# Block 1's matmuls over fifteen score pairs of slot 0, and a new order of VectorE and ScalarE in slot 2

### Which function is being tuned?

```python
x = x + attn(layernorm(x))            # x: (16, 2048, 1024) f32
x = x + ffn(layernorm(x))

def attn(x):                          # H = 8 heads over regroupings of the rows
    q = (x @ Mq).reshape(B, 8, 2048, 64)
    k = (x @ Mk).reshape(B, 8, 2048, 64)
    v = (x @ Mv).reshape(B, 8, 2048, 128)
    w = softmax(einsum('bhik,bhjk->bhij', q, k) * 0.125, axis=2)   # over i
    return einsum('bhij,bhjv->bhiv', w, v).reshape(B, 2048, 1024)

def ffn(x):                           # main product plus a gated low-rank path
    base = x @ W.T
    proj = l2norm(x @ Wp.T + bp)                       # 256 wide
    lw = softmax(proj @ l2norm(sim) * exp(min(temp, ..)))  # 4 experts
    ret = lw at its argmax, 0 elsewhere
    return base + sum_e ret[e] * (x @ Wd[e].T) @ Wu[e].T   # ranks 1, 2, 4, 8
```

### Which lines change?

On TensorE, slot 0 handed out block 1's matmuls (and U0 to U3) in twelve groups of eight, one behind each of the score pairs 1 to 12, and the preparation in pairs 12 to 15. Now the 96 units stand in pairs 1 to 15, six or seven to a pair; the preparation of the logits' weights stands in pairs 7 to 14, one part each, its bias in pair 14, and the token means of block 2 come behind pair 11 instead of pair 9. ScalarE's first norm of block 2 moves from behind 20 exponentials of slot 0 to behind 24. In slot 2 VectorE does the first logits before, not behind, the last four norm slices of block 4, and ScalarE runs one exponential more before its squares, norms and gates.

```diff
--- before.py
+++ after.py
@@ -780,14 +780,15 @@
                     else:
                         values(t, u - 4, first=n8, count=1)
 
-            def first_blocks(i):
-
-                if i < 4:
-                    next_block(0, 8 * i, 8)
-                elif i < 8:
-                    values(0, (0, 2, 1, 3)[i - 4], 0, "U")
-                else:
-                    next_block(0, 8 * (i - 4), 8)
+            def first_blocks(first, end):
+
+                for n in range(first, end):
+                    if n < 32:
+                        next_block(0, n, 1)
+                    elif n < 64:
+                        values(0, (0, 2, 1, 3)[n // 8 - 4], 0, "U", n % 8, 1)
+                    else:
+                        next_block(0, n - 32, 1)
 
             def slot(t):
                 scores(t, 0)
@@ -852,13 +853,13 @@
                 scores(0, pair)
                 if pair == 0:
                     queries(-1, 1)
-                if 1 <= pair < 13:
-                    first_blocks(pair - 1)
-                if pair == 9:
+                if pair:
+                    first_blocks((32 * pair - 32) // 5, 32 * pair // 5)
+                if pair == 11:
                     first_means(0)
-                if pair >= 12:
-                    prep_logits(2 * pair - 24, 2)
-                if pair == 15:
+                if 7 <= pair < 15:
+                    prep_logits(pair - 7, 1)
+                if pair == 14:
                     prep_bias()
 
 
@@ -1455,8 +1456,8 @@
             first_apply(t + 2, 0)
             add_attention(t, 0)
             values(t, 3)
+            logits(t, 0)
             first_apply(t + 2, 1)
-            logits(t, 0)
             logits(t, 1)
             winner(t)
             gate_down(t)
@@ -1669,9 +1670,9 @@
 
             exps(0, 0, 2)
             queries(-1, 1)
-            exps(0, 2, 18)
+            exps(0, 2, 22)
             first_norm(2)
-            exps(0, 20, 12)
+            exps(0, 24, 8)
             exps(1, 0, 24)
             first_norm(3)
             exps(1, 24, 8)
@@ -1685,15 +1686,15 @@
             second_norm(t)
             exps(t, 10, 5)
             first_norm(t + 2)
-            exps(t, 15, 4)
+            exps(t, 15, 5)
             squares(t, 0)
-            exps(t, 19, 2)
+            exps(t, 20, 2)
             squares(t, 1)
-            exps(t, 21, 1)
+            exps(t, 22, 1)
             norms(t)
-            exps(t, 22, 2)
+            exps(t, 23, 2)
             gates(t)
-            exps(t, 24, 8)
+            exps(t, 25, 7)
 
             for t in range(3, NBLK - 1):
                 exps(t, 0, 6)
```

### Where does the old version spend its time?

One profiled execution on the slowest core, in us unless ns is written; L12 is line 12 of the kernel. 1 busy time (PEld: TensorE's weight loads), 2 busy tenths in 40 slices (PEclk: granted clock), 3 DMA queues, 4 the chain that ended last, 5 costly groups with the idle time before them and its releaser, 6 DMA issues.

```text
span 844.6 us, 17290 instructions; the slowest of 8 cores (839.4 to 844.6 us)
## 1 busy us (share of the span) xinstructions
PE 814.6 (96%) x5190; PEld 436.1 (52%) x5190; DVE 508.8 (60%) x1128; ACT 616.3 (73%) x1291; POOL 203.1 (24%) x166
## 2 busy tenths in 40 slices
PE   3899999899999999999999999999999999999998
PEld 3545444454645555464555546455554645554556
DVE  4553476565665666566566656656665665446576
ACT  3686887677787777778777777777777777778821
POOL 0000131312323041232304123230412323052430
PEclk9997999999999999999999999999999999999999
DMA  8757230130302213030221303022131301203012
GB/s 241 165 153 170 55 113 2 50 114 16 121 28 92 73 50 113 27 133 6 97 66 52 113 25 139 1 100 64 51 113 43 122 1 51 64 1 151 10 42 100
DMA packets 13319, 66.05 MB, mean 78 GB/s; under 512 B 1968, under 2 KB 3504, under 8 KB 6320
## 3 DMA queue, kind: packets, MB, share of 16 engines
q1 hardware_dynamic: 11472, 59.89, 20.4%
q0 software_dynamic: 1760, 5.08, 3.8%
HBM read 49.33 MB, written 16.78 MB: 78 GB/s over the span
## 4 chain that ended last, share of the span: by engine, by line
PE 90%; DVE 3%; issue 2%; DMA 2%; ACT 2%; SPq 0%; DVEq 0%; ACTq 0%
PE ps_x L558 16%; PE ps_o L598 14%; PE ps_m L575 13%; PE ps_m L699 13%; PE ps_o L600 12%; PE ps_m L669 7%; PE ps_m L651 6%; PE ps_m L633 3%; DMA s_x<-xn 2%; PE ps_m L704 2%; PE ps_m L615 1%; ACT s_E L1548 1%; PE ps_o L749 1%; DVE s_h1g L1165 1%; PE ps_m L718 0%
## 5 line engine op out<-in xcount | busy, mean ns | idle before, releaser
L1548 ACT ACTIVATE s_E<-ps_x 128x1024 bf16<-128x1024 f32 x512 | 520.8, 1022 | 166.1 <-PE ps_x L560 164.9
L598 PE MATMUL ps_o<-s_E,s_vs 128*128 128x512 bf16 x512 | 196.0, 383 | 0.9 <-DVE s_vs L1041 0.9
L600 PE MATMUL ps_o<-s_E,s_vs 128*128 128x512 bf16 x512 | 194.8, 380 | 0.0
L575 PE MATMUL ps_m<-s_wv,s_h1T 128*128 128x512 bf16 x512 | 122.0, 380 | 0.4 <-DVE s_vr L1021 0.3
L699 PE MATMUL ps_m<-s_h,s_wwt 128*128 128x256 bf16 x960 | 121.5, 273 | 0.1
L482 POOL TENSOR_TENSOR s_xsq<-s_x 128x1024 f32<-128x1024 f32 x15 | 28.4, 1893 | 375.8 <-DVE s_x L1229 375.8
L699 PEld LDWEIGHTS ps_m<-s_h,s_wwt 128*128 128x128 bf16 x960 | 90.3, 98 | 26.2 <-issue 13.5
L558 PE MATMUL ps_x<-s_qn,s_ks 64*128 64x512 bf16 x256 | 97.1, 379 | 6.5 <-ACT s_E L1548 6.0
L1548 ACT ACTIVATION_READ_ACCUMULATOR s_E<-ps_x 128x1 f32 x512 | 102.3, 200 | 0.0
L558 PE MATMUL ps_x<-s_qn,s_kn 64*128 64x512 bf16 x256 | 99.8, 390 | 2.0 <-ACT s_qn L1613 1.3
L560 PE MATMUL ps_x<-s_qn,s_ks 64*128 64x512 bf16 x256 | 99.8, 390 | 0.0
(11 more groups left out here) (144 smaller groups left out, 1024.1 us busy)
## 6 DMA issues: line engine op xcount, KB each, us to landing
s_x<-xt SPq DMA_DIRECT2D x15, 1024.0 KB, 6.7
y<-s_x SPq DMA_DIRECT2D x15, 1024.0 KB, 4.0
s_xg<-xn SPq DMA_DIRECT2D x14, 1024.0 KB, 6.0
s_ks<-s_kn SPq DMA_DIRECT2D x30, 128.0 KB, 4.6
s_wwt<-wk SPq DMA_DIRECT2D x2, 1024.0 KB, 12.0
s_E<-wq SPq DMA_DIRECT2D x2, 1024.0 KB, 19.9
s_wv<-wv POOLq DMA_DIRECT2D x2, 1024.0 KB, 13.3
s_wwt<-wwt POOLq DMA_DIRECT2D x1, 2048.0 KB, 19.5
```

Source lines behind the costliest of these rows:

```text
L575: mm = e.matmul(out[:], h1T[b % 2][:, d, tt * 128:(tt + 1) * 128], wv[:, s * 4096 + d * 512:s * 4096 + (d + 1) * 512], start=(d == 0), sto ...
L598: e.matmul(ps_o[:, 0:512], w, et[:, 0:512], start=(i % 16 == 0), stop=(i % 16 == 15))
L600: e.matmul(ps_o[:, 512:1024], w, et[:, 512:1024], start=(i % 16 == 0), stop=(i % 16 == 15)).then_inc(p_o, 1)
L1548: e.activation(etile(g), ps_x[g % 2][:], AF.Exp, bias=0.0, scale=SCALE, accum_out=spart[b % 2][:, i:i + 1]).then_inc(a_e, 1)
```

### How fast was the old version?

| | us |
|---|---|
| median of 3 runs | 848.11 (847.97 to 954.65) |
| the profiled execution, its own time | 846.23 |
| span of its slowest core | 844.6 (cores 839.4 to 844.6) |
| TensorE matmul busy | 814.6 (96%) |
| ScalarE busy | 616.3 (73%) |
| VectorE busy | 508.8 (60%) |
| GpSimd busy | 203.1 (24%) |
| mean granted TensorE clock of the cores | 0.990 to 0.996 of full speed |

### Did it help?

About level: a run takes 0.20% more time than it did.

| | before | after |
|---|---|---|
| median, us | 846.91 (21 runs) | 848.62 (21 runs) |
| the profiled execution's own time | 846.23 | 849.78 |
| span of the slowest core | 844.6 | 848.1 |
| spans of all cores | 839.4 to 844.6 | 840.4 to 848.1 |

The ratio is 1.0020 (95% interval 1.0012 to 1.0027): 1.7 us slower, clear of the noise and far from 2%. (The highest times of both kernels, above 880 us, are disturbed runs that the ratio leaves out.)

The account below looks back on a forecast made before the run. The prediction took TensorE to bound nearly the whole span, 814.6 of 844.6 us busy. It summed 848.1 - 3 (slot 2) + 3.2 (slot 0) + about 0.5 (clock) = 848.8 us, range 845.0 to 852.0.

Parts of the forecast that it names:

- Slot 2 gives about 3 us: Slot 2: with logits first, TensorE's 2.96 us wait and most of the slow stretch go, about 4 us; net about 3 less.
- The price named for the gates: Slot 2: the gates' exponentials stand behind one more large exponential (1.02 us); gate matmuls wait about 1.2 us for them.
- Pairs 1 to 6 get about 2 us shorter: Slot 0: matmuls move from pairs that TensorE bounds into pairs 13 to 15, shortening pairs 1 to 6 by about 2 us.
- All cores wait 1.7 us for the logits' weights: Slot 0, pair 7: preparatory logits start near 50.5 us, their weights come near 52.2 us, a wait of 1.7 us.
- V0's copy ahead of the variance costs about 2.4 us on TensorE, about 1 us before: Slot 0: V0's copy waits for pair 12; ScalarE's norm and next exponential come late, about 2.4 us against about 1.
- V3's copy and the transposes hold up block 2's keys: Slot 0's end: V3 ends with pair 15; its copy (0.69 us) and both transposes (2.36 us) then precede block 2's keys.
- The terms as listed: Slot 0: about 2 us gained against three new waits; keys start near 79.9 instead of 76.72 us, 3.2 us later.
- About 0.5 us for the clock: Whole sum: some of the waits bring a slow stretch of their own, about 0.5 us added.
- The prediction's way to a faster kernel: Weights land in time, the three waits come short, slot 0 gains its 2 us, slot 2's gain stands: about 843 us.

### Why was the prediction right in time and direction, and where a step of it missed?

**The main cause.** The change made the kernel 1.7 us slower (848.62 against 846.91 us, ratio 1.0020) because VectorE's unchanged instruction order in slot 0 does not fit TensorE's new one, and the waits that follow cost more than the gain of slot 2. The tiles V0 to V3 are block 1's values. With the new spread of matmuls V0 and V3 are finished later, and their copies stand ahead of the variance of block 2 and ahead of its transposes in VectorE's list, though neither needs them. ScalarE then waits 2.60 us in front of an exponential, TensorE 0.95 and 0.61 us behind that (0.40 for the second on core 7) and 2.78 us for block 2's keys, and on every core its clock falls behind one or more of the new waits, to 0.62 to 0.84 of full speed in the lowest stretch of 8 us. With only these two orders mended, and the same spread, the kernel took 842.12 us (ratio 0.9938): the loss turned into a gain of 5.2 us. With the transposes alone put first it was 845.75 us (0.9986), 2.9 of the 6.9 us, which by itself is more than the loss; the other 4.0 come with the variance. That was not run alone, so the 4.0 us are a difference of two kernels.

Not all of it is new. The transposes cost nothing before: on the slowest core they were done at 69.78 us, 6.9 us ahead of the keys. But the variance stood behind V0's copy in the kernel before as well, where ScalarE waited 1.5 us and TensorE 0.43 and 0.61 us on every core. How much of the 4.0 us the kernel before would have gained by that move is open, as it was not run with it.

**Point by point.**

- *Slot 2 gives about 3 us.* Right. From the first statistics matmul of slot 2 to the last of the program the cores took 690.3 to 690.5 us instead of 693.4 to 693.6 (one core 691.9), and slot 2's part alone gave 845.01 us, a ratio of 0.9967, 2.8 us. The price named for the gates, one more exponential ahead of theirs, is there: 0.93 us of wait against 1.2 forecast, and 0.58 us for a score bank that was not forecast.
- *Pairs 1 to 6 get about 2 us shorter.* Right in kind, but less: pair 7 starts 16.1 us after the second queries of block 0 on core 0, and 17.4 us after them on a core of the kernel before whose queries ran as fast (core 6), which is 1.3 us. TensorE waits in these pairs for ScalarE's exponentials, 0.61, 0.41 and 0.43 us on core 6 of the changed kernel.
- *All cores wait 1.7 us for the logits' weights.* This step failed. Five of eight cores did not wait at all and one waited 0.27 us; the other two waited 2.39 and 3.01 us. The landing time differs from core to core (7.0 to 11.0 us after issue), and the issue and landing of the slowest core, 41.83 and 10.4 us, were taken for all. The trace of the kernel before already had both kinds: 7.2 to 7.3 us on four cores, 10.4 to 11.2 on four. It was not the main cause either: with the weights issued earlier no core waited, and the kernel took 848.42 us, ratio 1.0006 (0.9996 to 1.0015) against 1.0020 (1.0012 to 1.0027), 1.2 us less, which the two intervals do not quite set apart. With the preparation back in the last pairs, where no core waited for the weights either, the ratio was 1.0005, also short of a gain.
- *V0's copy ahead of the variance costs about 2.4 us on TensorE, about 1 us before.* The mechanism was right, its size too large. TensorE's waits there are 0.94, 0.95 and 0.61 us, 2.5 us in all, but the first is another thing, V1 waiting for the PSUM bank that V0's copy frees: with the variance first it stayed, and only the other two, 1.56 us, went. Before, these two were 1.04 us.
- *V3's copy and the transposes hold up block 2's keys.* Right: 2.77 to 2.78 us of wait on every core. The start of the keys, forecast at 79.9 us, was 76.0 to 79.0 on the six cores that waited 0.3 us or less for the weights, and 83.1 and 83.7 on the two others. Counted from the second queries it came 3.1 us later in the median of the cores (46.8 against 43.7 us), as forecast with 3.2, and 6.4 us later on the slowest (51.6 against 45.2). The terms as listed (2 us less, then 1.7, 1.4 and, for the copy and the transposes, 3.05 more) give 4.2 and not 3.2 us; what covers the difference the prediction does not say.
- *About 0.5 us for the clock.* Too small, the term that the sum mis-sized most. Cores 0 and 7 had waits of the same length up to the 0.94 and 0.95 us, but on core 7 the clock fell behind them, and block 2's keys came 48.1 us after the second queries instead of 45.5: 2.6 us. Core 6, with 3.01 us of wait for the weights, reached them after 51.6 us, 6.1 behind core 0, so about as much again was lost behind the wait as in it. In all, slot 0 was given 3.7 us; slot 0's part alone took 852.58 us, 5.8 us more than the kernel before (ratio 1.0068, interval 1.0047 to 1.0088, so 4.0 to 7.5), and the changed kernel lies 4.5 us by the ratios above the one with slot 2's part alone.

The forecast time, 848.8 us, lies 0.2 us from the measured 848.62, and that closeness is luck. The forecast change was 0.7 us and the measured one 1.7, so the change was 1.0 us too small; and it was added to 848.1 us, the median of three timings of the kernel before, where 21 timings gave 846.91, so the base was 1.2 us too high. The two errors cancel. The prediction's way to a faster kernel, about 843 us if the new waits come out short, is nearly what mending VectorE's two orders gave, 842.12 us.

**What the clock did.** In the changed kernel core 7 was granted 0.76, 0.81 and 0.62 of full speed in the three stretches of 8 us from 60 to 84 us, on which the waits stand, and with the two orders mended 1.00 in all three. The kernel before had its own slow stretch there, 0.50 to 0.76 on all cores from 68 to 76 us, on the thin pairs 13 to 15, and the first keys of block 2 took 3.0 to 3.6 us in it. With the even spread and the two orders mended they took 1.91 us, and that is a large part of what the spread gains once its waits are gone. Score matmuls took 0.60 to 0.63 us in the slow stretches and 0.37 to 0.39 outside: the two levels, 1.2 and 2.4 GHz. The Trainium skill, "TensorE: Matmul & The Clock Gate", Part 1, says the default state is throttled and that activity releases it. The trace agrees as far as slow stretches follow idle TensorE: the score matmuls right behind the 3.01 us of wait took 0.60 us.

### What carries over to other kernels?

When matmuls are moved in one engine's list, go through the lists of the engines that consume them: a copy of a result that now comes later holds up everything that stands behind it, needed or not. Here two moved calls were worth 6.9 us, four times the change's whole effect. Before a load's first use is moved earlier, look at its landing on every core and not on the slowest alone; and beside every new wait of TensorE set a second price for the clock that may fall behind it. A forecast of a small change is checked against the change measured, not against the time: the base has an error of its own, here 1.2 us.

### What did the runs show of the hardware?

- The same short waits bring a slow stretch on some cores and none on others. Cores 0 and 7 of the changed kernel both waited 0.94 and then 0.95 us between 61 and 65 us. Core 0 was granted 1.00 from 60 to 76 us, core 7 0.76 and 0.81. What decides it was not tested.
- Slot 2's old order, with its wait of 2.96 us, took 1.6 us more than the new one on core 6 of the kernel before, which had no slow stretch there, and 3.2 us more on the others, which had one.
- Four norm slices of VectorE took 1.38 us in slot 0. In slot 2 they took 4.73 us (before) and 3.95 us (after), where GpSimd's square and sums ran at the same time (146.66 to 151.24 us before), while the other four slices of the same slot, with GpSimd idle, took 1.38 us (after, core 6). The Trainium skill, "GPSIMD Engine Reference", 1. Specifications, says GpSimd's SBUF interfaces are shared with VectorE and contend with some of its instructions; the rows fit that, and no run took one of the two away.
- The weights' load of 1 MB landed 7.0 to 11.0 us after its issue behind the tokens' load, and 4.7 to 6.7 us in front of it.
